# Two graph layers in one kernel: another order of TensorE's work in the middle stage, and the last group split between two engines

## The edit

TensorE's order in a round is changed: the first two pairs of a group are formed in the round before, ahead of that round's messages, and the first products of a later group come behind the messages. In the last group ScalarE normalises four tiles and VectorE the other three (`late_rows`), that second half is turned and multiplied first, and the addition and the store to the table are made half by half (`late_messages`). The addition of `y` for that group comes behind them.

```diff
-            def store(g):
-                sp.wait_ge(s_hdc, g + 1)
-                sp.dma_start(table[g * GN:(g + 1) * GN, :]..., hd[:, g % 2, :, :]).then_inc(stored[g % 2], 16)
+            def store(g, a0=0, a1=G, late=0):
+                sp.wait_ge(s_hdc, g + 1 + late)
+                sp.dma_start(table[g * GN + a0 * P:g * GN + a1 * P, :]..., hd[:, g % 2, a0:a1, :]).then_inc(stored[g % 2], 16)
...
-            for g in range(GROUPS):
+            for g in range(GROUPS - 1):
                 store(g)
+            for n, k in enumerate((1, 0)):
+                store(GROUPS - 1, *HALVES[k], n)
...
             for k in range(2):
                 first(1, k)
+            for n in range(4, 6):
+                pair(n)
             for k in range(2):
                 first(2, k)
-            for g in range(GROUPS):
-                more = range(4 * (g + 1), 4 * min(g + 2, GROUPS))
-                for n in more[:-1]:
-                    pair(n)
+            for g in range(GROUPS - 1):
+                at = len(PAIRS) * (g + 1)
+                pair(at + 2)
                 turn(g, 0)
-                for n in more[-1:]:
-                    pair(n)
+                pair(at + 3)
                 turn(g, 1)
+                if g + 2 < GROUPS:
+                    pair(at + 4)
+                    pair(at + 5)
+                messages(g)
                 if g + 3 < GROUPS:
                     for k in range(2):
                         first(g + 3, k)
-                messages(g)
+            for k in (1, 0):
+                turn(GROUPS - 1, k)
+            messages(GROUPS - 1, (1, 0))
...
+            def late_rows(g):
+                a0, a1 = HALVES[1]
+                dve.wait_ge(s_y, g - 1)
+                dve.wait_ge(s_shift, g + 1)
+                for j in range(a0, a1):
+                    last = nc.vector.tensor_scalar(relu[:, g % 2, j, :], rows(g)[:, j, :], inv[:, j:j + 1], shift[:, j:j + 1], ALU.mult, ALU.add)
+                last.then_inc(s_late, 1)
+                dve.wait_ge(s_late, 1)
+                nc.vector.tensor_scalar(relu[:, g % 2, a0:a1, :], relu[:, g % 2, a0:a1, :], 0.0, None, ALU.max).then_inc(s_late, 1)
+
+            def late_messages(g):
+                dve.wait_ge(stored[g % 2], 16 * (g // 2))
+                for n, k in enumerate((1, 0)):
+                    a0, a1 = HALVES[k]
+                    dve.wait_ge(s_hd, 2 * g + n + 1)
+                    nc.vector.tensor_tensor(hd[:, g % 2, a0:a1, :], ps_m[:, a0 * P:a1 * P]..., db..., ALU.add).then_inc(s_hdc, 1)
...
+                if g == GROUPS - 1:
+                    late_rows(g)
                 if g:
                     store_messages(g - 1)
...
             g = GROUPS - 1
-            dve.wait_ge(s_relu, 2 * g + 2)
+            late_messages(g)
+            dve.wait_ge(s_relu, 2 * g + 1)
+            dve.wait_ge(s_late, 2)
             nc.vector.tensor_tensor(y[:, g, :, :], rows(g), relu[:, g % 2, :, :], ALU.add)
-            store_messages(g)
```

More of the change, by code:

```diff
@@ L931, in finish_attention @@
         (s_den, s_inverted, db_in, epsilon, s_bias, s_xb, s_scaled, s_part, s_stats, s_var,
-         s_dev, s_inv, s_shift, s_relu, s_y, s_turned, s_ht, s_hd, s_hdc) = (sem(k) for k in (
-             "den inverted db_in eps bias xb scaled part stats var dev inv shift relu y turned ht hd hdc").split())
+         s_dev, s_inv, s_shift, s_relu, s_late, s_y, s_turned, s_ht, s_hd, s_hdc) = (sem(k) for k in (
+             "den inverted db_in eps bias xb scaled part stats var dev inv shift relu late y turned ht hd hdc").split())
         parts = part_counts()
@@ L943, in load_x @@
                 sp.dma_start(rows(g), a["x"][g, :, :, :]).then_inc(x_in[g], 16)
-            def store(g):
-                sp.wait_ge(s_hdc, g + 1)
-                sp.dma_start(table[g * GN:(g + 1) * GN, :].rearrange("(t p) r -> p t r", p=P), hd[:, g % 2, :, :]).then_inc(stored[g % 2], 16)
+            def store(g, a0=0, a1=G, late=0):
+                sp.wait_ge(s_hdc, g + 1 + late)
+                sp.dma_start(table[g * GN + a0 * P:g * GN + a1 * P, :].rearrange("(t p) r -> p t r", p=P), hd[:, g % 2, a0:a1, :]).then_inc(stored[g % 2], 16)
             for g in range(1, 4):
@@ L954, in _ @@
             first_indices(sp, a, sources.idx, sources.idx_in)
-            for g in range(GROUPS):
+            for g in range(GROUPS - 1):
                 store(g)
+            for n, k in enumerate((1, 0)):
+                store(GROUPS - 1, *HALVES[k], n)
             for s in range(2):
-                sp.wait_ge(stored[s], 16 * ((GROUPS + 1 - s) // 2))
+                sp.wait_ge(stored[s], 16 * ((GROUPS + 1 - s) // 2 + 1 - s))
         @block.gpsimd
@@ L1010, in turn @@
                 a0, a1 = HALVES[k]
-                pe.wait_ge(s_relu, 2 * g + k + 1)
+                if g == GROUPS - 1 and k:
+                    pe.wait_ge(s_late, 2)
+                else:
+                    pe.wait_ge(s_relu, 2 * g + k + 1)
                 if g:
@@ L1016, in turn, with messages @@
                 last.then_inc(s_turned, 1)
-            def messages(g):
-                for k, (a0, a1) in enumerate(HALVES):
-                    pe.wait_ge(s_ht, 2 * g + k + 1)
+            def messages(g, halves=(0, 1)):
+                for n, k in enumerate(halves):
+                    pe.wait_ge(s_ht, 2 * g + n + 1)
                     if g:
@@ L1024, in messages @@
                         pe.wait_ge(s_inverted, 2)
-                    for j in range(a0, a1):
+                    for j in range(*HALVES[k]):
                         last = nc.tensor.matmul(ps_m[:, j * P:(j + 1) * P], ht[:, j * P:(j + 1) * P], project.dw[:, :], start=True, stop=True)
@@ L1076, in _ @@
                     act.wait_ge(s_y, g - 1)
-                for a0, a1 in HALVES:
+                order = (0, 1) if g < GROUPS - 1 else (1, 0)
+                for a0, a1 in HALVES[:2 if g < GROUPS - 1 else 1]:
                     for j in range(a0, a1):
@@ L1080, in _ @@
                     last.then_inc(s_relu, 1)
-                for k, (a0, a1) in enumerate(HALVES):
-                    act.wait_ge(s_turned, 2 * g + k + 1)
+                for n, k in enumerate(order):
+                    a0, a1 = HALVES[k]
+                    act.wait_ge(s_turned, 2 * g + n + 1)
                     if g:
@@ L1111, in store_messages @@
                                         db[:, :].unsqueeze(1).to_broadcast([P, G, D]), ALU.add).then_inc(s_hdc, 1)
+            def late_rows(g):
[10 more added lines that the diff above has]
+                for n, k in enumerate((1, 0)):
+                    a0, a1 = HALVES[k]
+                    dve.wait_ge(s_hd, 2 * g + n + 1)
+                    nc.vector.tensor_tensor(hd[:, g % 2, a0:a1, :], ps_m[:, a0 * P:a1 * P].rearrange("p (t f) -> p t f", t=a1 - a0),
+                                            db[:, :].unsqueeze(1).to_broadcast([P, a1 - a0, D]), ALU.add).then_inc(s_hdc, 1)
             def group(g):
```

## The program it belongs to

```python
h = jnp.maximum(_layernorm(x, axis=-1), 0.0)
x = x + _L0_gnn_ref(h, edge_index, edge_type_3, node_type_3, ...)   # attention
h = jnp.maximum(_layernorm(x, axis=-1), 0.0)
x = x + _L1_gnn_ref(h, edge_index, edge_attr_50, ...)               # convolution

# in _L0_gnn_ref, for each of three edge types t, with xw = x @ W[t]:
    num = segment_sum(w_edge[:, None] * xw[src], dst) + w_self[:, None] * xw
    out_sum = out_sum + num / denom[:, None] + bias[t]
# in _L1_gnn_ref:
    filters = silu(edge_attr @ fW1 + fb1) @ fW2 + fb2
    messages = (x[src] @ dW + db) * filters
    aggregated = segment_sum(messages, dst)
    return x + silu(aggregated @ uW1 + ub1) @ uW2 + ub2
```

## Baseline

| | |
|---|---|
| time, median of 3 | 5255.5 us (5254.51 to 5271.1) |
| profiled execution, its own time | 5246.92 us |
| its span | 5245.2 us |
| PE (TensorE) busy | 3721.2 us, 71% |
| POOL (GpSimd) busy | 3130.5 us, 60% |
| DVE (VectorE) busy | 2351.9 us, 45% |
| ACT (ScalarE) busy | 1593.8 us, 30% |

### Profiler output for the unedited kernel

The page is one execution under the profiler, slowest core; times in us unless marked ns, Lnnn a source line. Parts: engine busy times, 40 slices in busy tenths (PEclk is TensorE's granted clock), DMA queues, the critical chain, the costliest instruction groups (busy, mean ns, idle before and its releaser), DMA issues. The chain is left out here.

```text
span 5245.2 us, 54948 instructions
## 1 busy us (share of the span) xinstructions
PE 3721.2 (71%) x14371; PEld 2708.7 (52%) x14372; DVE 2351.9 (45%) x5537; ACT 1593.8 (30%) x4808; POOL 3130.5 (60%) x3270
## 2 busy tenths in 40 slices
PE   7666666667666676666756777677677676777868
PEld 5444444444444444444545556565565555565656
DVE  6566666666666666666642222222222222222223
ACT  4455445555545555455420100000000010100001
POOL 4666666666666666666456556665655666655653
PEclk9555555555555555555566665655656666655567
DMA  2222222222222222222122222222222222222222
GB/s 79 46 45 45 45 45 45 44 44 46 45 45 45 44 46 45 45 45 44 50 66 60 55 59 60 56 60 59 59 59 59 57 60 60 57 59 59 57 59 62
DMA packets 150585, 277.68 MB, mean 53 GB/s; under 512 B 77210, under 2 KB 91490, under 8 KB 146055
## 3 DMA queue, kind: packets, MB, share of 16 engines
q0 software_dynamic: 104064, 218.11, 17.8%
q1 hardware_dynamic: 46290, 58.74, 3.9%
q10 hardware_dynamic: 200, 0.48, 0.0%
HBM read 267.31 MB, written 9.73 MB: 53 GB/s over the span
## 5 line engine op out<-in xcount | busy, mean ns | idle before, releaser
L57 POOL DMA_INDIRECT ce_xg<-table,ce_idx x1612 | 1527.0, 947 | 1009.5 <-DVE ce_msg L1276 522.5
L57 POOL DMA_INDIRECT ae_xg<-table,ae_idx x1612 | 1539.3, 955 | 930.0 <-issue 468.2
L1203 ACT ACTIVATE ce_hid<-ce_ps_h,ce_fb 128x768 f32<-128x768 f32 x269 | 242.2, 900 | 2286.4 <-remote 1521.5
L1244 PE MATMUL ce_ps_h<-ce_ea,ce_fw 50*128 50x384 f32 x1076 | 657.4, 752 | 386.8 <-ACT ce_hid L1203 265.3
L1273 DVE TENSOR_TENSOR ce_ps_f<-ce_ps_f,ce_fb 128x768 f32<-128x768 f32 x269 | 259.4, 964 | 1361.2 <-remote 901.4
L654 PE MATMUL ae_ps_k<-ae_xg,ae_e 128*96 128x129 f32 x3224 | 832.3, 430 | 1.1 <-ACT ae_e L567 1.1
L1223 PEld LDWEIGHTS ce_ps_f<-ce_fw,ce_hid 128*128 128x128 f32 x3228 | 621.8, 287 | 374.9 <-issue 355.1
L1223 PE MATMUL ce_ps_f<-ce_fw,ce_hid 128*128 128x128 f32 x3228 | 710.7, 390 | 127.6 <-issue 127.0
L654 PEld LDWEIGHTS ae_ps_k<-ae_xg,ae_e 128*96 128x96 f32 x3224 | 685.3, 277 | 46.9 <-issue 45.5
L1232 PE MATMUL ce_ps_a<-ce_hot,ce_msg 128*128 128x32 f32 x3224 | 558.7, 327 | 187.7 <-issue 187.5
L1232 PEld LDWEIGHTS ce_ps_a<-ce_hot,ce_msg 128*128 128x128 f32 x3224 | 577.1, 267 | 185.8 <-issue 185.5
(11 more groups left out here) (146 smaller groups left out, 3225.2 us busy)
## 6 DMA issues: line engine op xcount, KB each, us to landing
ce_ea<-in_edge_attr SPq DMA_DIRECT2D x90, 450.0 KB
ae_xg<-table,ae_idx POOLq DMA_INDIRECT x1612
ce_xg<-table,ce_idx POOLq DMA_INDIRECT x1612
table<-pr_rows POOLq DMA_DIRECT2D x7, 462.0 KB, 4.1
pr_x<-in_x SPq DMA_DIRECT2D x7, 448.0 KB, 3.4
table<-fa_hd SPq DMA_DIRECT2D x7, 448.0 KB, 3.0
out_x<-y SPq DMA_DIRECT2D x7, 448.0 KB, 3.0
fa_x<-in_x SPq DMA_DIRECT2D x6, 448.0 KB, 7.0
```

What stands on the lines that cost most here:

```text
L57: eng.indirect_dma_start(out=out, out_offset=None, in_=table[:, :], in_offset=bass.IndirectOffsetOnAxis(ap=idx, axis=0)).then_inc(done, 16)
L1203: nc.scalar.activation(hid[:, b, :].rearrange("p (k e) -> p k e", k=2), ps_h[:, :].rearrange("p (k e) -> p k e", k=2)[:, :, 0:H], ACT.Silu ...
L1244: last = nc.tensor.matmul(ps_h[:, k * 512:k * 512 + H], fw1[:, :], ea[:, s // LOAD, q:q + H], start=True, stop=True)
```

## Timing with the edit

| | before | after |
|---|---|---|
| time, median of 19 runs | 5260.95 us (5246.14 to 5276.01) | 5281.13 us (5267.82 to 5288.53) |
| profiled execution, its own time | 5246.92 us | 5280.26 us |
| its span | 5245.2 us | 5278.6 us |
| middle stage in that profile | 78.47 us | 95.60 us |

A forecast was written before the change was run, and what follows sets the result against it. The prediction took the change to act only on the short middle stage, whose rounds pass between VectorE and TensorE, the latter with little room. It summed 5255.5 - 4 (rounds) - 2 (last group) = 5249.5 us, range 5241 to 5257 us.

The forecast's parts named there:

- the stage is short and only a small share can move: Middle stage, from about 2600 to 2674 us of a 5245 us span: any gain or loss is a small share.
- way to the other side: Rounds: later group's first products come late, delaying ScalarE's square root in four rounds, 1 to 2 us each; about 5261 us.
- 4 us come off the rounds because VectorE waits less for the pairs: Six groups' rounds: early pairs cut VectorE's ring wait; 6 to 9 us if TensorE had room, counted as 4 us.
- the split last group saves 2 us: Stage's end: sharing seven tiles saves perhaps 1.5 us, halving the last addition and store 0.4 us; counted as 2 us.

## Afterwards

### Why the prediction was wrong

The change made the kernel 20 us slower (5260.95 to 5281.13 us, ratio 1.0036, interval 1.0026 to 1.0046), because the first products of the later group became the last link of a closed loop through all engines. In program order TensorE forms the early pairs, then the messages, then the first products; ScalarE scales four of their seven tiles before it takes the square root of the current group; without that VectorE has no reciprocal, ScalarE nothing to normalise and TensorE nothing to turn. Two engines' orders close the loop, and TensorE's clock falls in the wait that it makes. With the first products alone put back ahead of the early pairs and messages, the middle stage took 75.1 us, against 95.6 us with the change and 78.5 us before it (the runs that alter one thing are from another chip, on which single instructions of the stage last the same).

One turn of the loop in the timeline of the kernel after (start us, us, engine, line; idle before in brackets):

```profile
2646.01 2.80 ACT L1091 ACTIVATE fa_relu<-fa_x,fa_shift,fa_inv 128x128 f32<-128x128 f32 x7 [0.50 <-DVE fa_shift L1165]
...
2647.72 1.12 PE L1020 MATMUL fa_ps_h<-cst,fa_relu 128*128 128x128 f32 x4 [2.78 <-ACT fa_relu L1091]
...
2649.73 1.13 DVE L1116 SCALAR_TENSOR_TENSOR fa_x<-ring,fa_r,fa_x 128x128 f32<-128x128 f32 x4 [1.20 <-PE ring L881]
...
2650.65 3.78 PE L881 MATMUL ring<-pj_w,sums 128*128 128x128 f32 x16 [0.32 <-DVE fa_x L1116]
...
2654.23 1.77 PE L1031 MATMUL fa_ps_m<-pj_dw,fa_ht 128*128 128x128 f32 x14
...
2655.83 2.62 PE L881 MATMUL ring<-pj_w,sums 128*128 128x128 f32 x22
2656.92 1.14 ACT L1072 ACTIVATE fa_scaled<-ring,fa_r 128x128 f32<-128x128 f32 x4 [6.08 <-PE ring L881]
2657.94 0.31 ACT L1082 ACTIVATE fa_dev<-fa_moments,fa_eps 128x7 f32<-128x7 f32 x1
...
2658.28 0.20 DVE L1163 RECIPROCAL fa_inv<-fa_dev 128x7 f32<-128x7 f32 x1 [4.39 <-ACT fa_dev L1082]
```

Read downwards, each line comes behind the one above it, by a wait or by the order of its engine, from one normalisation at 2646.01 to the next at 2659.52: 13.5 us, where the same round took 9.4 us before. The last brackets give the sign: ScalarE stood 6.08 us at the scaling and VectorE 4.39 us at the reciprocal, although VectorE had its moments at 2652.8.

- **That the stage is short and only a small share can move: right, but the share was not small enough.** The prediction gave 0.89 to a change within 0.3%, and the time moved by 0.36%. The stage went from 78.5 to 95.6 us, 17.1 of the 20 us. But "within 0.3%" has its limit at 15.8 us, a fifth of the stage, and the stage lost more than that. The range, too, ended at 5257 us, below the 5261 us that the prediction itself gave for its way to the other side.
- **That 4 us come off the rounds because VectorE waits less for the pairs: wrong in its net, and this is the step that failed.** VectorE's wait for the ring fell from 12.6 to 7.4 us, as forecast. But the time was not won, because VectorE then stood 18.9 us for the square root. The sum took away the wait that was seen and did not ask what the engine would wait for next. With the first products put back ahead of the pairs and messages, and all else of the change kept, the four rounds that form such products fell from 53.0 to 34.6 us (38.6 before the change) and the stage to 75.1 us; that kernel took 0.9975 of the time before (0.9957 to 0.9993). So most of the forecast gain was there, 3.1 of 4 us over the six rounds, and the place of the first products undid it.
- **The way to the other side was seen, and its size was wrong.** The prediction named late first products that hold ScalarE's square root, at 1 to 2 us in four rounds, and forecast the opposite. Three of the four rounds lost 4.1 to 4.5 us. Two things were left out. First, before the change a late square root was hidden: with the first products moved behind the messages in the old kernel, and nothing else, ScalarE waited 2.17 us for them in a round, VectorE was still busy with late pairs, and the stage took 78.7 us against 78.5. The early pairs took that cover away, and put their own time ahead of the products as well. Second, the clock.
- **TensorE's clock was not in the sum.** In rounds 2 to 6 before the change, TensorE waited 0.83 to 1.31 us for the normalised rows, and the granted clock stayed at 1.00 (2.4 GHz). After, in four rounds, it stood idle for 2.78 us, and the granted clock was then 0.50 (1.2 GHz) through the turns and the early pairs, whose 16 instructions took 3.78 us; 16 such instructions took 1.95 us before. With eight extra products in that idle stretch the clock stayed at 1.00, the round fell from 13.5 to 10.9 us and the stage from 95.6 to 82.7 us. So 12.9 us of the stage went with the clock, as long as the order stays; 7.7 us more, down to the 75.1 us with the first products put back, went with the order and its wait. The page "TensorE: Matmul & The Clock Gate" of the Trainium skill says in its Part 1 ("What's actually happening") that throttled is the default state and that activity releases it; the trace agrees, 0.50 after the idle stretch and 1.00 with work in it.
- **That it is ScalarE's place in line: shown.** With TensorE's order left as changed and ScalarE scaling the later products behind its normalisation, the stage took 71.5 us, with rounds of 7.3 to 8.3 us; in time 0.9983 of before (0.9965 to 1.0002). The page "Perfetto Trace Analysis" of the Trainium skill, "Tensor Engine Instruction", calls ScalarE's queue strictly first in, first out; the square root that starts only behind the scaling at 2656.92, though its moments were there some 4 us earlier, agrees.
- **That the split last group saves 2 us: right.** From the last reciprocal to the next stage it took 9.66 us in place of 11.99, and 9.37 to 9.83 us in three other kernels with the split; 11.65 us in the one without it. The forecast had 1.5 us from the shared normalisation and 0.4 us from the last addition, with the transfer unchanged. The two traces give 1.2 us up to the start of the last addition, 0.4 us in it and 0.7 us behind it, up to the next stage; so the sum is right in part by luck.

What stays open: rounds 5 and 6, in which no first products are formed, became 3.5 us longer; with the extra products they took 8.11 and 6.95 us in place of 9.03 and 8.72, so 2.7 of the 3.5 us went with the clock. The head of the stage became 1.6 us longer with the change and stayed 1.9 us longer with the first products of the rounds put back. There, too, early pairs stand ahead of first products (those of the third group), and with ScalarE scaling later the head was 13.4 us, as before; putting those pairs alone back was not tried. The 3 us between the 20 us of the medians and the 17.1 us of the stage lie within the interval.

### What to carry to other kernels

Before a piece of work is moved up in an engine's order, list what it pushes down, and look on the consumer's engine at what stands behind that consumer in line: here a scaling that nobody needed yet stood ahead of a square root that everybody needed. A wait that is taken away uncovers the next one, so the gain is the difference to the next wait's end, not the wait's length. If the new wait leaves TensorE idle, price what follows at the lower clock too; either engine's order could be mended here, and that of the consumer gave the shorter stage (71.5 us against 75.1), though in time the two cannot be told apart (0.9983 and 0.9975 of before).

### What was not expected of the hardware

An idle stretch of 2.78 us in each of four rounds was followed by a granted clock of 0.50 through the turns and the early pairs (2647.71 to 2654.23), while before the change, with 1.31 us of waiting at most at the same place in rounds 2 to 6, it was 1.00. So extra work that nothing reads, eight products of 1.95 us in all per round, made the stage 12.9 us shorter.

One more lengthening lies in the loop. VectorE's shift of seven columns (`fa_shift`), which stands between the reciprocal and the normalisation, took 0.17 us in four of seven rounds before the change, but 0.97 us at the start of four rounds after it. In the loop above it ended at 2659.49 us, as an addition of GpSimd ended (1.26 us from 2658.21); two such shifts before the change, of 0.63 and 0.65 us, ended with a GpSimd addition as well. That GpSimd holds it up is not shown by a run that moves the addition alone; by these durations it is an estimated 0.3 to 0.8 us of what each of the rounds 2 to 5 lost.
